# Order of maxima and low halves on VectorE in a turn of cross attention

**Profiler page.** How to read it: one execution, slowest core, us unless ns; L and a number is a source line. 1 busy time by engine, 2 the same in 40 slices (tenths; PEclk the granted TensorE clock), 3 DMA queues, 4 the chain that set the end, 5 groups by cost and what they waited for, 6 DMA issues and landing times.

```text
span 258.1 us, 6634 instructions
## 1 busy us (share of the span) xinstructions
PE 231.7 (90%) x2198; PEld 151.0 (58%) x2198; DVE 218.6 (85%) x503; ACT 163.3 (63%) x305; POOL 124.9 (48%) x172
## 2 busy tenths in 40 slices
PE   7769999699999999994997959979999999999992
PEld 2726344366676776763765737656667566566562
DVE  1899999999999999986697699886598999778785
ACT  1579799477778877757357438745556466565651
POOL 4550000655556775537246756659873950322311
PEclk9999999889999999999899999999999999999999
DMA  6970000198777677884396576879000000100001
GB/s 229 410 330 3 1 1 0 36 129 165 139 134 133 131 143 134 163 152 92 62 127 116 112 136 128 120 127 145 3 1 0 3 0 0 43 1 0 0 0 41
DMA packets 71547, 23.82 MB, mean 92 GB/s; under 512 B 67758, under 2 KB 71015, under 8 KB 71399
## 3 DMA queue, kind: packets, MB, share of 16 engines
q1 hardware_dynamic: 71328, 23.47, 44.3%
q10 hardware_dynamic: 199, 0.09, 0.1%
HBM read 6.26 MB, written 0.52 MB: 26 GB/s over the span
## 4 chain that ended last, share of the span: by engine, by line
PE 42%; DVE 28%; issue 9%; ACT 7%; DMA 6%; POOL 4%; DVEq 1%; SPq 1%; ACTq 0%; POOLq 0%
DVE halves L700 7%; PE ps_o L920 6%; PE ps_s L920 6%; PE ps_s L922 6%; PE ps_s L921 6%; PE ps_o L922 5%; PE ps_o L921 5%; DVE x_tok L863 5%; DMA pt<-halves 5%; ACT g_hi L553 4%; DVE v_lo L840 4%; DVE w_att L685 3%; DVE z L604 2%; PE ps_t L1028 2%; PE ps_t L920 2%
## 5 line engine op out<-in xcount | busy, mean ns | idle before, releaser
L309 POOL TENSOR_SCALAR halves<-w_att,scaled 128x512 f16<-128x512 f32 x48 | 34.8, 743 | 76.1 <-DVE scaled L694 73.8
L465 ACT ACTIVATE w_att<-w_att,shift 128x589 f32<-128x589 f32 (+1 forms) x64 | 50.0, 782 | 28.8 <-DVE w_att L685 28.2
L700 DVE SCALAR_TENSOR_TENSOR halves<-w_att,scaled,halves 128x512 f16<-128x512 f32 x64 | 55.3, 885 | 3.1 <-POOL halves L309 3.1
L685 DVE TENSOR_SCALAR_CACHE_REDUCE w_att<-ps_s 128x589 f32<-128x589 f32 (+1 forms) x64 | 48.9, 766 | 10.5 <-PE ps_s L922 10.1
L920 PE MATMUL ps_o<-pt,v_hi 128*128 128x128 f16 x256 | 48.4, 223 | 6.7 <-DMA pt<-halves 5.8
L921 PE MATMUL ps_o<-pt,v_hi 128*128 128x128 f16 x256 | 48.0, 221 | 0.0
L922 PE MATMUL ps_o<-pt,v_lo 128*128 128x128 f16 x256 | 48.0, 221 | 0.0
L920 PE MATMUL ps_s<-kv_hi,g_hi 128*128 (+2 forms) x128 | 37.9, 297 | 4.2 <-DVE w_att L685 4.2
L921 PE MATMUL ps_s<-kv_lo,g_hi 128*128 (+2 forms) x128 | 37.8, 296 | 0.0
L548 ACT ACTIVATE v_hi<-ps_s 128x512 f32<-128x512 f32 x36 | 21.5, 597 | 22.9 <-PE ps_s L922 22.7
L365 POOL TENSOR_TENSOR g_lo<-v_lo,g_hi 128x512 f16<-128x512 f32 x13 | 15.7, 1211 | 36.7 <-ACT g_hi L553 36.6
(11 more groups left out here) (172 smaller groups left out, 529.1 us busy)
## 6 DMA issues: line engine op xcount, KB each, us to landing
w_s<-in_w_ffn SPq DMA_DIRECT2D x1, 3456.0 KB, 15.5
pt<-halves SPq DMA_TRANSPOSE x64, 3.2
x_tok<-in_x SPq DMA_DIRECT2D x2, 256.0 KB, 4.8
w_att<-in_wk_t SPq DMA_DIRECT2D x1, 512.0 KB, 4.6
w_att<-in_wq_t SPq DMA_DIRECT2D x1, 512.0 KB, 5.6
w_att<-in_wv_t SPq DMA_DIRECT2D x1, 512.0 KB, 6.8
pt<-in_L_xattn_Wo SPq DMA_DIRECT2D x1, 512.0 KB, 7.8
out<-x_tok SPq DMA_DIRECT2D x1, 256.0 KB, 2.6
```

The lines of the kernel that those rows point to most:

```text
L309: pool.tensor_scalar(halves[:, p, t, 0, :], probs[:, p, t, 0:SEQ], scaled[:, p * QT + t:p * QT + t + 1], 1.0, ALU.mult, ALU.mult).then_inc ...
L465: act.activation(e, e, ACT.Exp, scale=-1.0, bias=shift[:, c], accum_out=denom[:, c]).then_inc(exp_done, 1)
L685: dve.tensor_scalar(w_att[:, bass.ds((p * QT + t) * KEYS, KEYS)], ps_s[bank][:, 0:KEYS], -EXP_SCALE, None, ALU.mult, ALU.min, accum_out=sh ...
L700: dve.scalar_tensor_tensor(halves[:, p, t, 1, :], probs[:, p, t, 0:SEQ], scaled[:, p * QT + t:p * QT + t + 1], halves[:, p, t, 0, :], ALU. ...
```

**Starting point.**

| | before |
|---|---|
| median of 3 runs | 261.96 us (259.81 to 262.06) |
| profiled execution, its own time | 259.93 us |
| its span | 258.1 us |
| TensorE matmul busy | 231.7 us (90%) |
| VectorE busy | 218.6 us (85%) |
| ScalarE busy | 163.3 us (63%) |
| GpSimd busy | 124.9 us (48%) |

**Task.**

```
q = ln @ Wq + bq;  kv = concatenate([xn, ln]) @ Wkv + bkv      # 512 + 77 = 589 keys
sim = einsum('bhid,bhjd->bhij', q * DH ** (-0.5), k)
attn = softmax(sim);  out = einsum('bhij,bhjd->bhid', attn, v)
x = x + tanh(g_xattn) * (out @ Wo + bo)                          # then norm, top-2 routing, experts
```

**Change tried.** In a turn VectorE takes maximum 0, low half 0, maximum 1, low half 1 and so on, each with the hook `between` behind it. Before, maxima 0 and 1 came first and low halves 2 and 3 last. The instructions are the same ones.

```diff
                 row_recip(u + 1, q)
-                maximum(0)
-                maximum(1)
-                low(u + 1, 0, q)
-                between(0)
-                maximum(2)
-                low(u + 1, 1, q)
-                between(1)
-                maximum(3)
-                low(u + 1, 2, q)
-                between(2)
-                low(u + 1, 3, q)
-                between(3)
+                for t in range(QT):
+                    maximum(t)
+                    low(u + 1, t, q)
+                    between(t)
```

**Effect.** Run time went up by 1.5%.

| | before | after |
|---|---|---|
| median, same chip, 4 runs each | 261.66 us | 265.03 us |
| profiled execution, its own time | 259.93 us | 265.08 us |
| its span | 258.1 us | 263.3 us |
| VectorE busy | 218.6 us | 227.6 us |
| TensorE matmul busy | 231.7 us | 234.2 us |

The kernel became slower: ratio 1.0146, 95% interval 1.0101 to 1.0191. The predicted 260.3 us and the range up to 262.7 us miss it.

A forecast was written before the change was run, and what follows sets the result against it. TensorE and VectorE, both nearly full, turn in one ring; after the change VectorE sets the turn. Loop 0.8 us gained, unrolled turns 1.6 gained and 0.8 lost: 1.6 us gained, 260.3 us, range 257.3 to 262.7.

The forecast's parts named there:

- a ring: Attention loop: scores, maximum 1, low half 0, its 3.2 us transposing DMA and TensorE's product set a turn of 7.39 us.
- The first step: Attention loop: with maximum 1 behind low half 0, the first transpose starts about 0.8 us earlier and TensorE's 0.27 us stall goes.
- The period of 7.39 us: Attention loop before the change: length of one turn, read by the two maxima.
- The second step: Loop: VectorE sets the turn, regains 0.23 to 0.29 us, loses 0.08 and about 0.1; net about 0.1 a turn.
- the term for the low halves: Loop turn: low half 2 moves under GpSimd's context work and costs about 0.1 us, from 1.00 us against 0.86.
- The other term: Loop turn: low half 0 comes one maximum behind the scale GpSimd needs first, an estimated loss of 0.08 us.
- 0.8 us of net gain: Six unrolled turns: 1.6 us gained by low halves in holes, 0.8 us lost where maximum 1 is stuck behind low half 0.
- The strongest way to the other side: Late maxima 1 to 3 and longer low halves beside GpSimd cost 0.2 us in each of fourteen turns: about 264.8 us.
- The late maxima: Maxima 1 to 3, 0.7 to 1.0 us later, hold up scores and exponentials; expected to be absorbed by bank reuse and exponentials.

The follow-up runs named there:

- the tail alone: Against the kernel before, only maximum 3 was moved behind low half 2, the rest as before: 262.82 us, ratio 1.0037.

**Why the prediction was wrong.**

The prediction had two steps: the alternating order breaks a ring in which the first low half waits behind the second maximum, and what VectorE pays for this is small, an estimated 0.08 us for waiting on GpSimd and 0.1 us for a low half that moves beside GpSimd's context work.

The first step held in direction. With the low half's second input moved from SBUF to PSUM in both orders, the alternating order took 249.58 us and the old one 257.75; after the change as made, the second maximum no longer waits (0.29 us before) and TensorE's weight loads of transposed tiles, in most of the loop, waited 0.4 us in all instead of 1.6. One part is open: in the old order with the PSUM operand a loop turn took 7.56 us, no less than the 7.46 us with the collisions. The period of 7.39 us in the prediction is the distance of two maxima that waited unequally; from reciprocal to reciprocal it is 7.46, which changes nothing else.

The second step failed, by its size, in the term for the low halves. The four low halves of a turn hold VectorE for 3.84 us instead of 3.03, so they grew by 0.81 us and not by 0.1. The prediction charged only low half 2, which grew by 0.33 us, and put low halves 0 and 1 at nothing; they grew by 0.31 and 0.17 us. The other term, 0.08 us of waiting on GpSimd, came out as forecast: low half 0 starts 0.78 us after the maximum ahead of it, where 0.70 is the spacing without a wait. The growth of the low halves is the main cause of the slowdown: a low half and a GpSimd instruction that meet do not run side by side, the later one stands still until the other is done. The 0.81 us less the 0.29 us regained ahead of the first low half are the 0.52 us by which the turn grew (7.46 to 7.98). Over the eight turns of the loop that is 4.1 us of the 5.2 us between the two profiled executions; the medians differ by 3.4 us, as the profiled execution of before was a quick one. The standstill is shown from two sides: GpSimd's own instructions stretch at the same places (1.12 us for a high half that takes 0.69, 0.78 for a cast that takes 0.44), and with a PSUM operand in the low half both stretchings vanish in the unchanged alternating order, the turn falls to 6.81 us and the kernel to 249.58 us.

The Trainium skill describes this in "SBUF — State Buffer", section "Who interferes with whom": a VectorE instruction with two SBUF inputs contends with a GpSimd instruction that reads SBUF. In its "Summary: rules for kernel authors" the same page of the Trainium skill says of such a pair that "the second one to issue **fully blocks** until the first finishes". This trace agrees: low half 0 ended 0.54 us after GpSimd's second high half did, though it had started 0.63 us ahead of that end. The section "Who interferes with whom" of the Trainium skill's page lets a VectorE instruction with at most one SBUF input, outside the 2-port modes, go free; this trace agrees too, with maxima that read PSUM at 0.76 to 0.77 us beside any GpSimd work, and so does the run with the PSUM operand, with low halves at 0.74 to 0.75 us.

The mistake was in reading the 0.86 us of low half 0 as its price beside GpSimd's high halves. In the old order it starts at 101.31, 0.3 us before the last high half ends at 101.63, and stands still for that long only:

```profile
99.60 2.03 POOL L309 TENSOR_SCALAR halves<-w_att,scaled 128x512 f16<-128x512 f32 x3 [2.65 <-DVE scaled L694]
101.59 1.14 POOL L317 TENSOR_TENSOR ctx_p<-w_att,scaled 128x308 f32<-128x308 f32 x1
```

One maximum earlier it starts just after the second high half has begun. The 1.00 us of low half 1 was likewise compared with 0.86, which itself holds a standstill, and not with the 0.74 us of a low half that meets nothing. The true price stood in the trace of the kernel before. Ahead of the loop, its first unit already alternates maxima and low halves, and its timeline of VectorE reads:

```profile
48.02 1.18 DVE L700 SCALAR_TENSOR_TENSOR halves<-w_att,scaled,halves 128x512 f16<-128x512 f32 x1 [0.16 <-POOL halves L309]
...
49.81 1.16 DVE L700 SCALAR_TENSOR_TENSOR halves<-w_att,scaled,halves 128x512 f16<-128x512 f32 x1
...
51.59 1.08 DVE L700 SCALAR_TENSOR_TENSOR halves<-w_att,scaled,halves 128x512 f16<-128x512 f32 x1
...
53.29 0.74 DVE L700 SCALAR_TENSOR_TENSOR halves<-w_att,scaled,halves 128x512 f16<-128x512 f32 x1
```

Within 0.01 us these are the four durations of every loop turn after the change.

The unrolled turns, where I counted 0.8 us of net gain, lost 0.3 (54.16 to 54.47 us, at a granted clock of 0.97 and 0.95). In five of the six the first three low halves collide as in the loop (1.17, 1.16 and 1.08 us), and in the turn where GpSimd is late VectorE now waits 3.10 us for the first high half (2.14 before), with the second maximum still to do behind it. What each of these is worth there was not measured apart.

The strongest way to the other side was named with 264.8 us, 0.2 us in each of fourteen turns, and a slowdown of over 1% was given a chance of 0.10. The time is close (265.03), the way only in part, so the nearness is partly luck: the low halves beside GpSimd it named were the cause, in eight turns of 0.52 us rather than fourteen of 0.2. The late maxima it also named are not needed: they come as late in the order with the PSUM operand, and that turn is the shortest of all (6.81 us).

With the low half of tile 0 moved alone the time did not change (261.83 against 261.54 us): a loop turn has 0.28 us more for low halves and 0.29 us of wait regained. With the maximum of tile 3 moved alone it took 262.82 us.

**What to carry to other kernels.**

When a VectorE instruction with two SBUF inputs is moved, lay it over GpSimd's timeline at its new place, and price it by what GpSimd will be in the middle of, not by its mean duration at the old place. Two maxima in a row from PSUM were a shield here: they let GpSimd work through its own list while VectorE used no shared operand. Breaking a real ring pays only while the engine that becomes the new limit has room; VectorE had about 0.3 us a turn, and the move cost it 0.8. Before pricing an order, look whether the same order already runs somewhere in the trace.

**What the runs showed of the hardware.**

The blocked instruction takes less time behind the block than alone. After the change low halves 0, 1 and 2 ended 0.54, 0.54 and 0.55 us after the GpSimd instruction that they stood behind, against 0.74 us for a low half alone. On the other side the third high half ended 0.56 us after low half 0, against 0.69 alone. So a collision costs the rest of the other instruction less 0.1 to 0.2 us.

The later one by the start stamps is not always the one that waits when the two start within some hundredths of a us. In the kernel before, low half 1 starts at 102.78 and takes 1.00 us, while a cast of GpSimd that starts at 102.80 takes its usual 0.44.

In all eight turns of the loop after the change the first three low halves collide, at 1.17, 1.16 to 1.17 and 1.08 us. The meetings themselves do not come from the collisions: with the PSUM operand in the same order low halves 1 and 2 also start 0.09 us behind the product (97.21 and 97.12) and 0.15 us behind the subtraction (98.56 and 98.41), at no cost. With the tail alone moved the loop instead settles into turns of 7.22 and 7.97 us by turns.
